# Normed rows made by ACT instead of DVE in a mixture-of-experts and attention kernel

## The diff under test

The eight norm operations of a normalisation, (x - mean) * rstd on DVE, become eight activations on ACT, x * rstd + (-mean * rstd), with scale and bias by partition. DVE makes the bias with one more small product at the end of the statistics. rstd and the bias have two buffers each; ACT's norm also waits for the low halves of rows that read the old contents of its buffer. The norm keeps its place in the plan. On ACT the copy of the high halves now comes ahead of the copies of the turned rows at the same place.

```diff
-        rstd = sb("rstd", [P, TILES])
+        rstd = sb("rstd", [P, 2, TILES])
+        nmr = sb("nmr", [P, 2, TILES])
...
+            def normalise(c, n, lows):
+                g = n % 2
+                act.wait_ge(rstd_ready, n + 1)
+                if n >= 2:
+                    act.wait_ge(xn_turned, 2 * (n - 1))
+                    act.wait_ge(split_lo, lows)
+                for t in range(TILES):
+                    last = act.activation(xn[:, g, t, :], X[:, c * TILES + t, :], ACT.Identity, bias=nmr[:, g, t:t + 1],
+                                          scale=rstd[:, g, t:t + 1])
+                last.then_inc(xn_ready, 1)
+
...
+                    if "norm0" in at:
+                        normalise(chunk_of(L, s), n0, f - 1)
+                    if "norm1" in at:
+                        normalise(chunk_of(L, s), n1, f if L >= 2 else f - 1)
...
+                    if "split" in at:
+                        split_high(L, s, n1)
                     if "turn1" in at:
                         take_xnT(n1, 0, c0)
                         take_xnT(n1, 1, c1)
                         if f == 0:
                             take_attention_weights()
-                    if "split" in at:
-                        split_high(L, s, n1)
...
-            def stats(c):
+            def stats(c, n):
+                g = n % 2
...
+                if n >= 2:
+                    dve.wait_ge(xn_ready, n - 1)
...
-                    last = dve.scalar_tensor_tensor(rstd[:, :], sq[:, :], 1.5, rstd[:, :], ALU.add, ALU.mult)
-                    if k < ROOT_ROUNDS - 1:
-                        step(last)
-                last.then_inc(rstd_ready, 1)
-
-            def normalise(c, n):
-                dve.wait_ge(rstd_ready, n + 1)
-                if n >= 2:
-                    dve.wait_ge(xn_turned, 2 * (n - 1))
-                for t in range(TILES):
-                    last = dve.tensor_scalar(xn[:, n % 2, t, :], tile_of(c, t),
-                                             mv[:, t, 0:1], rstd[:, t:t + 1], ALU.subtract, ALU.mult)
-                last.then_inc(xn_ready, 1)
+                    step(dve.scalar_tensor_tensor(rstd[:, g, :], sq[:, :], 1.5, rstd[:, g, :], ALU.add, ALU.mult))
+                settle()
+                dve.scalar_tensor_tensor(nmr[:, g, :], mv[:, :, 0], -1.0, rstd[:, g, :], ALU.mult, ALU.mult).then_inc(rstd_ready, 1)
...
```

More of the change, by code:

```diff
@@ L873, in stats @@
                 settle()
-                step(dve.tensor_scalar(rstd[:, :].bitcast(I32), ve[:, :].bitcast(I32), -0.5, float(ROOT_SEED), ALU.mult, ALU.add))
+                if n >= 2:
+                    dve.wait_ge(xn_ready, n - 1)
+                step(dve.tensor_scalar(rstd[:, g, :].bitcast(I32), ve[:, :].bitcast(I32), -0.5, float(ROOT_SEED), ALU.mult, ALU.add))
                 step(dve.tensor_scalar(half_var[:, :], ve[:, :], -0.5, None, ALU.mult))
@@ L877, in stats @@
                     settle()
-                    step(dve.tensor_tensor(sq[:, :], rstd[:, :], rstd[:, :], ALU.mult))
+                    step(dve.tensor_tensor(sq[:, :], rstd[:, g, :], rstd[:, g, :], ALU.mult))
                     settle()
@@ L1105, in parts @@
                     if "stats0" in at:
-                        stats(c)
-                    if "norm0" in at:
-                        normalise(c, n0)
+                        stats(c, n0)
                     if "soft1" in at:
@@ L1119, in parts @@
                             dve.wait_ge(xload[PER_GROUP], 16 * PER_GROUP)
-                        stats(c)
-                    if "norm1" in at:
-                        normalise(c, n1)
+                        stats(c, n1)
                     if "low" in at:
```

## The program it belongs to

```python
# x: (32, 256, 128) fp32; 8 experts, the best 2 of each token, hidden 512, 16 heads
def ffn(x):                       # x as (8192, 128)
    top_w, top_i = top_k(x @ gate_w + gate_b, 2)
    combine = (softmax(top_w)[:, :, None] * one_hot(top_i, 8)).sum(1)
    out = sum(combine[:, e:e+1] * (gelu(x @ w1[e] + b1[e]) @ w2[e] + b2[e]) for e in range(8))
    return out + gelu(x @ ws1 + bs1) @ ws2 + bs2
def attn(x):                      # q, k, v from x; scores are q^T k over the tokens, 8 x 8 per head
    ...
x = x + 0.5 * ffn(layernorm(x))
x = x + attn(layernorm(x))
x = x + 0.5 * ffn(layernorm(x))
```

## The kernel as it stood

| | before |
|---|---|
| time, median of 3 runs (lowest to highest) | 1017.05 us (1016.69 to 1017.26) |
| profiled execution: its time, its span | 1016.49 us, 1014.8 us |
| TensorE (PE) busy | 834.8 us, 82% |
| DVE busy | 702.9 us, 69% |
| GpSimd (POOL) busy | 579.7 us, 57% |
| ACT busy | 478.6 us, 47% |
| chain that ended last, by engine | PE 29%, DVE 28%, POOL 17%, issue 9%, ACT 4%, DMA 3% |

### One profiled run, no edit

How to read it: one execution, slowest core, us unless ns; L and a number is a source line. 1 busy time by engine, 2 the same in 40 slices (tenths; PEclk the granted TensorE clock), 3 DMA queues, 4 the chain that set the end, 5 groups by cost and what they waited for, 6 DMA issues and landing times.

```text
span 1014.8 us, 28725 instructions
## 1 busy us (share of the span) xinstructions
PE 834.8 (82%) x9547; PEld 735.9 (73%) x9578; DVE 702.9 (69%) x2070; ACT 478.6 (47%) x1064; POOL 579.7 (57%) x543
## 2 busy tenths in 40 slices
PE   2265877988788999989999989488699988898994
PEld 2243767967688889988776769488588987897763
DVE  4795677567867877778689697487586736455565
ACT  1152445544545465555554435345355664564531
POOL 3473662477773175733577205707433378777775
PEclk9977799999989999999999999799799998998997
DMA  3863434436534446434343325224244663796632
GB/s 119 258 151 112 112 107 119 111 112 143 135 88 123 109 115 141 116 83 116 98 110 85 92 58 107 69 77 114 64 106 115 155 143 111 161 175 132 165 104 73
DMA packets 232791, 118.87 MB, mean 117 GB/s; under 512 B 141583, under 2 KB 223310, under 8 KB 232654
## 3 DMA queue, kind: packets, MB, share of 16 engines
q1 hardware_dynamic: 216270, 83.44, 33.9%
q0 software_dynamic: 16384, 33.59, 12.6%
HBM read 25.99 MB, written 59.51 MB: 84 GB/s over the span
## 4 chain that ended last, share of the span: by engine, by line
PE 29%; DVE 28%; POOL 17%; issue 9%; ACT 4%; DMA 3%; SPq 1%; ACTq 0%; POOLq 0%; DVEq 0%
POOL yg L536 13%; DVE gl L1094 7%; POOL slots_in L522 4%; PE yps L671 4%; PE yps L672 4%; PE yps L673 4%; DVE X L1034 3%; DVE xn L892 3%; ACT g L778 3%; PE hps L648 3%; PE hps L649 3%; PE hps L647 3%; DVE st L867 3%; PE c L615 2%; PE c L577 2%
## 5 line engine op out<-in xcount | busy, mean ns | idle before, releaser
L522 POOL DMA_INDIRECT slots_in<-xhl,idx x256 | 287.5, 1123 | 339.9 <-DVE idx L955 231.2
L778 ACT ACTIVATE g<-hps,b1t 128x256 f32<-128x256 f32 (+1 forms) x832 | 351.4, 521 | 134.5 <-PE hps L649 130.8
L671 PE MATMUL yps<-w2h,g 128*128 (+1 forms) x1920 | 345.8, 225 | 32.2 <-DVE gl L1094 32.2
L1094 DVE TENSOR_TENSOR gl<-g 128x1024 bf16<-128x1024 f32 x240 | 287.4, 1222 | 116.0 <-ACT g L778 113.4
L672 PE MATMUL yps<-w2l,g 128*128 (+1 forms) x1920 | 344.9, 225 | 0.0
L673 PE MATMUL yps<-w2h,gl 128*128 (+1 forms) x1920 | 344.9, 225 | 0.0
L536 POOL DMA_INDIRECT yg<-slots_out,gix x256 | 283.5, 1107 | 85.6 <-issue 76.8
L648 PE MATMUL hps<-xT,w1h 128*128 128x256 bf16 (+1 forms) x832 | 247.1, 297 | 2.4 <-issue 0.9
L647 PE MATMUL hps<-xT,w1h 128*128 128x256 bf16 (+1 forms) x801 | 235.0, 293 | 16.5 <-issue 16.2
L649 PE MATMUL hps<-xT,w1l 128*128 128x256 bf16 (+1 forms) x832 | 246.6, 296 | 0.0
L671 PEld LDWEIGHTS yps<-w2h,g 128*128 128x128 bf16 x1920 | 194.2, 101 | 39.3 <-issue 29.8
(11 more groups left out here) (139 smaller groups left out, 681.3 us busy)
## 6 DMA issues: line engine op xcount, KB each, us to landing
slots_out<-yout SPq DMA_DIRECT2D x88, 256.0 KB
slots_in<-xhl SPq DMA_DIRECT2D x16, 512.0 KB, 3.8
slots_in<-zero SPq DMA_DIRECT2D x54, 128.0 KB, 5.8
X<-in_L_attn_x_dram SPq DMA_DIRECT2D x8, 512.0 KB, 6.1
wst<-in_L_ffn_w_dram SPq DMA_DIRECT2D x16, 256.0 KB, 4.0
slots_in<-xhl,idx POOLq DMA_INDIRECT x256
yg<-slots_out,gix POOLq DMA_INDIRECT x256
out_dram<-X SPq DMA_DIRECT2D x32, 128.0 KB
```

What stands on the lines that cost most here:

```text
L522: pool.indirect_dma_start(xbuf[:, :], bass.IndirectOffsetOnAxis(idx[:, f % 2, a:a + 1], 0), xhl[:, f % 2, a % TILES, :], None).then_inc(sc ...
L671: pe.matmul(bank[:, t, :], gh, at_expert(w2h, e, cols), start=False, stop=False)
L778: last = act.activation(g32[:, n % 2, j, own], hps[j][:, own], ACT.Gelu, bias=b1t[:, bass.ds(e * HC + j, 1)])
L1094: dve.tensor_tensor(gl[:, g, j:j + 2, :], g32[:, g, j:j + 2, :], top_halves(g32[:, g, j:j + 2, :]), ALU.subtract)\
```

## Forecast, written ahead of the run

The prediction took DVE as the late engine where it feeds TensorE. 13 passages at about 2 us give 26 us at most, half given back, so minus 13 us: 1004 us, between 990 and 1018.

## Timing with the edit

Run time went down by 2.9%.

| | before | after |
|---|---|---|
| time, median of 4 runs (lowest to highest) | 1016.93 us (1016.69 to 1017.26) | 986.12 us (983.39 to 989.26) |
| ratio, 95% interval | | 0.9711 (0.9683 to 0.9739) |
| profiled execution: its time, its span | 1016.49 us, 1014.8 us | 986.34 us, 984.6 us |
| TensorE (PE) busy | 834.8 us | 825.5 us |
| DVE busy | 702.9 us | 658.7 us |

The account below looks back on a forecast made before the run.

Parts of the forecast that it names:

- DVE is late where the change acts: Where DVE feeds TensorE: transposes waited 79.2 us for normed rows; the norm line holds about 30 us of the last-ending chain.
- two kinds of passage: At 405 us, norm behind 2.36 us of low halves, about 2 us saved; at 446.67 us, leaving a DVE run saves 1.88.
- ACT's operation costs about 0.29 us: On ACT: 192 added operations, priced by a 128x128 copy of 286 ns, about 55 us on an engine 47% busy.
- the norm gets no shorter: For whoever waits for normed rows: eight times 0.29 us on ACT against 2.27 us on DVE, so only order can win.
- 13 passages of 2 us, 26 us at most: Norm line's share of the chain, about 30 us, is some 13 passages of 2.3 us; about 2 us each gives 26.
- Half of it is given back: Half of the 26 us is lost to ACT's order and to stretches where TensorE sets the pace, leaving minus 13 us.
- The new order on ACT: High halves ahead of turned rows on ACT: low halves start earlier, first gates about 1 us later; no term in sum.
- The strongest way to the other side: In-order ACT holds back next block's GELUs: 2.3 us at half of 24 places, 28 us, giving 1032 us; slower, chance 0.18.

## Review

### Why the prediction was wrong in size and right in direction

The main cause of the gain: the 24 normalisations no longer take 2.2 us each of DVE's in-order queue, and in the stages with normalisations DVE's lateness is passed on. With the norm on ACT, but operations of the old length put back on DVE for nobody's use, the kernel took 1006.29 us instead of 986.12: 20 of the 31 us hang on DVE's time. With ACT left alone and the norm shortened on DVE from 2.2 to 0.81 us (one wide operation, which leaves out the scales of seven of eight tiles), the time fell by about 35 us, as much as the 33 us taken from DVE. In one busy stretch DVE's run from the first combination to the second following low halves went from 16.59 to 12.88 us, and back to 16.99 us with the time put back.

Point by point:

- *DVE is late where the change acts, and two kinds of passage gain about 2 us each, one that leaves a DVE run and one where the norm no longer stands behind low halves.* The first kind is shown above, with 3.7 us for two norms. The second failed at the place it was read from: the time from the start of the low halves to TensorE's Gram products fell only from 4.7 to 4.1 us. TensorE's down products need the same low halves; in the kernel before they left the Gram products only 0.43 us to wait for the norm, and in the kernel after the Gram products began right behind them, 0.8 us after the norm on ACT had ended.
- *ACT's operation costs about 0.29 us, and the norm gets no shorter.* It took 480 ns, and eight of them 3.19 us, against 2.14 to 2.27 us on DVE; ACT's busy time rose by 69.5 us, not 55. The price came from a copy without scale and bias by partition. For this form the Trainium skill (ScalarE: Activation LUTs, "What ACT_TABLE_LOAD costs") gives 186 ns plus 0.833 ns an element and about 93 ns for each operand by partition, an estimate of 479 ns; the trace agrees, with a median of 478 ns.
- *13 passages of 2 us, 26 us at most.* This is the step that failed: the 53 us taken off DVE had no term of their own, and only places where the norm itself stood on one chain were counted. The net gain alone, 31 us (27 with ACT's old order), is above that cap, and with one wide operation in place of the eight on ACT it was 50 us (ratio 0.9505). When the norm was cut by 1.4 us on DVE, about 35 us came back, as much as 24 x 1.4 us, as if all 24 were on the path. The cap from a line's share of the chain did not hold here, where removing the line also moved up what stood behind it on its engine.
- *Half of it is given back.* The norm's move alone, with ACT's old order, gave 27 us (987.42 us, ratio 0.9732). A price on ACT does exist: one wide operation in place of eight won another 21 us for 45 us of ACT time, and twice the operations cost 54 us for 72 us more of ACT busy time. So the net gain exceeds 13 us because the gross gain is larger than the cap, and not because ACT's order was free; the gross gain itself was not measured apart.
- *The new order on ACT, high halves ahead of the copies of turned rows, gains on one side and loses on the other.* It was given no term in the sum and is worth 6 to 7 us by itself (1007.85 us against 1014.9, ratio 0.9939): the first low halves on DVE had waited 9.1 us for high halves that stood behind other ACT work. With the move it adds only 1 to 2 us, which the intervals don't resolve; where its early lead goes late in the kernel stays open.
- *The strongest way to the other side, GELUs held back by the norm.* The mechanism is real: with eight more operations behind each norm on ACT the kernel took 1039.58 us, and DVE's low halves waited 185.7 us for GELUs in place of 141.8. At the change's size DVE's relief outweighs it.

What remains open is how the gain splits. In one sequence, the new order on ACT brings 1014.9 us to 1007.85, the move with DVE's time kept brings 1006.29, which the intervals don't tell apart, and taking the time off DVE brings 986.12. In another, the move with the old order brings 27 us and leaves the order 1 to 2. A microsecond of DVE time was worth 0.4 us when operations that nobody waits for were put back (20 us for 50), and about 1 us when the norm itself got shorter on DVE (35 us for 33), where the queue and the wait for the norm both shrink; the two were not measured apart. The wait totals are no guide to it: the transposes' wait for normed rows fell by 32 us with the change, and stayed just as low in the kernel with DVE's time put back, which was 20 us slower. GpSimd's indirect DMA operations took 571.0 us in all before, 564.7 with the change and 573.3 with DVE's time put back; whether these few microseconds are part of the 20 was not tested.

### What to carry to other kernels

Price a step that leaves a late in-order engine by its time on that engine at every place where the queue is full, and not by how often the step itself appears on one chain; here that time came back at 0.4 to about 1 us for each microsecond. The chain shows which engine is late, not a cap. Before counting a gain at a place, look at what else the waiting engine needs there: TensorE's down products left the Gram products only 0.43 us to win. Before a step goes to an engine with much idle time, ask where in its order it will stand: idle time elsewhere did not make ACT's time behind the norms free (54 us of time for 72 us of ACT work). Many small operations by partition are the first thing to look at on either engine, since their fixed part was most of the norm's price; the one wide operation used here as a measure leaves out seven of eight scales, and a form that keeps them is not shown.

### What the runs showed of the hardware

The norm of a 128x1024 chunk took 0.81 us on DVE as one operation and 2.14 to 2.27 us as eight; on ACT 1.24 us as one and 3.19 us as eight. From the two widths, 342 and 808 ns on DVE and 478 and 1240 ns on ACT, the part that doesn't grow with the elements is about 275 ns and 370 ns an operation (808 - 342 ns over 896 elements is 0.52 ns each; 1240 - 478 ns is 0.85 ns each). The Trainium skill (VectorE: DVE Perf Modes, "The TRN2 errata — SBUF-src ops pay a fixed extra latency per instruction") says that a large tile pays such a fixed cost once and small tiles pay it each; these four numbers agree.

TensorE's own busy time fell by 9.3 us (834.8 to 825.5) for as many recorded matmuls (9547), and its idle time within the span by 20.9 us (180.0 to 159.1). Between the ends of the first and the fourth block the mean granted clock was 0.76 of full speed before and 0.79 after, and 0.73 with DVE's time put back, each a mix of the two levels of 1.2 and 2.4 GHz. The three stretches, before, after and with DVE's time put back (from and to, and length, us; then busy us of PE, PEld, DVE, ACT and POOL; then the clock, the DMA share and GB/s):

```profile
56.50:100.94 44.44, 25.64 (x215) 17.35 (x217) 32.17 (x113) 14.26 (x26) 25.41 (x17) 0.76 0.51 130
...
45.62:88.01 42.39, 23.27 (x215) 15.56 (x217) 30.76 (x108) 17.33 (x33) 23.82 (x21) 0.79 0.57 143
...
46.27:94.24 47.97, 26.00 (x217) 17.35 (x217) 32.03 (x113) 17.11 (x33) 29.49 (x21) 0.73 0.47 123
```

Ahead of the stretch the granted clock was 1.00 in all three kernels, and TensorE had been busy 17.81 of 56.50, 16.74 of 45.62 and 18.00 of 46.27 us, which does not put the three clocks in order. TensorE's busy time in the stretch follows the clock, so a part of the 9.3 us goes with a higher granted clock; how much of the gain that is was not separated.
